# Moments of six layer norms taken batch by batch in the stage in front, and the norm's scaling split between VectorE and GpSimd

## What was changed

A helper takes the moments of the four tiles of a batch, and five stages (stacked attention, quantised, wide attention, channel mixing, experts) call it behind their adds to x. In four of them VectorE calls it right behind the batch's last add; in the stacked attention at unit 13 of the quad whose unit 11 has the last add, and behind the add for the last batch. It is called when the stage's output is x, so for the norms before L1x, L1f, L2x, L2f, L3x and L3f (the first). Those norm stages skip their own moments. Where no gain is given, VectorE then scales six of eight tiles and GpSimd two, and ScalarE none. Other norms are as before. The moments are written to a small tensor and copied to mean_var, which now lives over all stages behind the first block.

```diff
+def tile_moments(nc, dve, C, tile, n):
+    dve.drain()
+    for i in range(n):
+        nc.vector.bn_stats(C.stats[:, i, :], C.x[:, tile + i, :])
+    dve.drain()
+    for i in range(n):
+        nc.vector.bn_aggr(C.batch_mv[:, i, :], C.stats[:, i, :])
+    dve.drain()
+    nc.vector.tensor_copy(C.mv[:, bass.ds(tile, n), :], C.batch_mv[:])
...
 # norm_stage
-    OF_DVE = (0, 1, 4, 5) if gain is None else tuple(range(GT))
-    OF_ACT = (2, 6, 7) if gain is None else tuple(range(GT)) if both else ()
-    OF_POOL = (3,) if gain is None else ()
+    taken, C.moments_taken = C.moments_taken and src is C.x, False
+    OF_DVE = tuple(range(GT)) if gain is not None else (0, 1, 2, 4, 5, 6) if taken else (0, 1, 4, 5)
+    OF_ACT = (tuple(range(GT)) if both else ()) if gain is not None else () if taken else (2, 6, 7)
+    OF_POOL = () if gain is not None else (3, 7) if taken else (3,)
...
                 def moments(g):
+                    if taken:
+                        return
...
                 def root(g):
-                    act.wait_ge(var_ready, g + 1)
+                    if not taken:
+                        act.wait_ge(var_ready, g + 1)
...
 # wide attention, add_output
                                                 ALU.add).then_inc(out_taken, 1)
+                    tile_moments(nc, dve, C, b * QT, QT)
...
 # channel mixing, and in the same way the quantised stage
                             nc.vector.tensor_tensor(x_tile, x_tile, gated[:], ALU.add)
                             dve.drain()
+                        tile_moments(nc, dve, C, b * QT, QT)
...
 # stacked attention, pieces
                         if u == 11:
                             add_output(b - 1, 3)
+                        if u == 13 and res is C.x:
+                            tile_moments(nc, dve, C, (b - 1) * QT, QT)
...
                 for t in range(QT):
                     add_output(B - 1, t)
+                if res is C.x:
+                    tile_moments(nc, dve, C, (B - 1) * QT, QT)
...
 # experts, per batch
                     ins.then_inc(added, 1)
-
+                    if out is None:
+                        tile_moments(nc, dve, C, b * QT, QT)
```

More of the change, by code:

```diff
@@ L49, in __init__ @@
         self.zeros = sb("zeros", [P, D])
+        self.mv = self.stats = None
+        self.moments_taken = False
         self.eps = sb("eps", [P, 2])
@@ L142, in sb @@
             return ctx.enter_context(nc.sbuf_tensor(f"{name}_{uid}", shape, dt))
-        stats = sb("stats", [P, 2, GT, 6])
-        mv = sb("mean_var", [P, TILES, 2])
+        stats = sb("group_stats", [P, 2, GT, 6])
+        mv = sb("mean_var", [P, TILES, 2]) if C.mv is None else C.mv
         square, std, rstd = sb("mean_square", [P, TILES]), sb("std", [P, TILES]), sb("rstd", [P, TILES])
@@ L774, in _ @@
                 add_output(B - 1)
+    C.moments_taken = True
     C.end_stage()
@@ L2721, in _ @@
                     add_output(B - 1, t)
+                if res is C.x:
+                    tile_moments(nc, dve, C, (B - 1) * QT, QT)
+    C.moments_taken = res is C.x
     C.end_stage()
@@ L3019, in _ @@
                     ins.then_inc(added, 1)
+                    if out is None:
+                        tile_moments(nc, dve, C, b * QT, QT)
+    C.moments_taken = out is None
     C.end_stage()
@@ L3095, in build @@
         for name in stages or steps:
+            if name != "L0x" and C.mv is None:
+                C.mv = ctx.enter_context(nc.sbuf_tensor("mean_var", [P, TILES, 2], F32))
+                C.batch_mv = ctx.enter_context(nc.sbuf_tensor("batch_mean_var", [P, QT, 2], F32))
+                C.stats = ctx.enter_context(nc.sbuf_tensor("tile_stats", [P, QT, 6], F32))
             steps[name]()
```

## What the kernel has to compute

```python
def _layernorm(x, axis=-1, eps=1e-05):
    m = jnp.mean(x, axis=axis, keepdims=True)
    v = jnp.var(x, axis=axis, keepdims=True)
    return (x - m) / jnp.sqrt(v + eps)
...
x = x + L0_xattn(ctx, ctx, _layernorm(x), ...)   # deformable attention
x = x + L0_ffn(_layernorm(x), ...)               # sparse experts
x = x + L1_xattn(_layernorm(x), ctx, ...)        # stacked attention, 16 heads
x = x + L1_ffn(_layernorm(x), ...)               # quantised feed forward
x = x + L2_xattn(_layernorm(x), ctx, ...)        # wide attention
x = x + L2_ffn(_layernorm(x), ...)               # channel mixing
x = x + L3_xattn(_layernorm(x), ctx, ...)        # stacked attention
x = x + L3_ffn(_layernorm(x), g1, g2, ...)       # inside: two RMS norms with gains, attention, experts
```

## Where the time went without the edit

| what | before |
|---|---|
| time, median of 3 runs | 6180.14 us (6169.9 to 6185.45) |
| the profiled execution's own time | 6178.89 us |
| its span | 6177.1 us, mean granted TensorE clock 0.894 |
| busy: PE, DVE, ACT, POOL | 4875.7, 3651.1, 2148.2, 1948.9 us |
| norm stage before the L3 cross attention, first bn_stats to the end of the last copy | 4340.89 to 4367.42 us |
| norm stage before the L3 feed forward, the same | 5008.34 to 5042.68 us |

### Its profile

The page is one execution under the profiler, slowest core; times in us unless marked ns, Lnnn a source line. Parts: engine busy times, 40 slices in busy tenths (PEclk is TensorE's granted clock), DMA queues, the critical chain, the costliest instruction groups (busy, mean ns, idle before and its releaser), DMA issues. The chain is left out here.

```text
span 6177.1 us, 85869 instructions
## 1 busy us (share of the span) xinstructions
PE 4875.7 (79%) x26588; PEld 2475.3 (40%) x26588; DVE 3651.1 (59%) x7125; ACT 2148.2 (35%) x3809; POOL 1948.9 (32%) x1730
## 2 busy tenths in 40 slices
PE   6888888864958998469999999985699968888323
PEld 4555555532743333234444444433233334444212
DVE  4877777771026665756666666665566655555612
ACT  3222222211324655233333333331365543444000
POOL 2666666652231110003334333430211101110044
PEclk7999999976978999779999999998799989999666
DMA  3433333322633221000000000000222212221026
GB/s 101 125 85 87 86 86 86 83 67 83 200 116 75 65 64 41 14 27 1 1 0 0 0 0 0 0 6 0 59 70 62 66 43 58 62 65 38 1 97 134
DMA packets 267796, 348.11 MB, mean 56 GB/s; under 512 B 109288, under 2 KB 192362, under 8 KB 262444
## 3 DMA queue, kind: packets, MB, share of 16 engines
q1 hardware_dynamic: 226860, 250.92, 15.1%
q0 software_dynamic: 40704, 94.24, 5.6%
HBM read 252.99 MB, written 90.70 MB: 56 GB/s over the span
## 5 line engine op out<-in xcount | busy, mean ns | idle before, releaser
L2697 DVE TENSOR_REDUCE neg_max<-ps_scores 128x1 f32<-128x512 f32 (+3 forms) x1536 | 917.1, 621 | 576.4 <-PE ps_scores L2341 316.3
L2567 ACT ACTIVATE exps<-ps_scores_T 128x512 f32<-128x512 f32 (+3 forms) x1536 | 798.0, 543 | 867.6 <-PE ps_scores_T L2356 506.5
L1556 POOL DMA_INDIRECT gathered<-kv_table,row_index x768 | 795.1, 1035 | 502.0 <-issue 233.3
L2341 PE MATMUL ps_scores<-k_stack,q_stack 96*128 96x512 bf16 (+4 forms) x1536 | 571.4, 373 | 117.4 <-DVE neg_max L2697 89.0
L1751 PE MATMUL ps_picked<-ctx_T,kv_parts 128*64 128x512 bf16 x5376 | 613.2, 383 | 11.1 <-DVE ctx_T L1949 6.0
L731 DVE TENSOR_TENSOR exps<-ps_scores_T,max_spread 128x1024 f32<-128x1024 f32 x256 | 313.3, 1224 | 505.9 <-PE ps_scores_T L511 440.3
L2356 PE MATMUL ps_scores_T<-q_stack,k_stack 98*128 98x512 bf16 (+4 forms) x1536 | 555.0, 363 | 52.3 <-DMA q_stack<-max_parts 24.7
L1949 DVE TENSOR_SCALAR ctx_T<-index_all,key_numbers 128x1024 bf16<-128x1024 f16 x896 | 382.5, 489 | 198.4 <-PE ps_picked L1751 152.7
L651 ACT ACTIVATE exps<-exps 128x1024 f32<-128x1024 f32 x256 | 270.5, 1057 | 448.2 <-DVE exps L731 448.2
L1751 PEld LDWEIGHTS ps_picked<-ctx_T,kv_parts 128*64 128x64 bf16 x5376 | 293.9, 111 | 309.8 <-issue 43.8
L438 POOL TENSOR_TENSOR total<-total,exps 128x1024 f32<-128x1024 f32 x128 | 300.8, 2350 | 297.0 <-ACT exps L651 297.0
(11 more groups left out here) (451 smaller groups left out, 8098.6 us busy)
## 6 DMA issues: line engine op xcount, KB each, us to landing
index_all<-index_rows SPq DMA_DIRECT2D x224, 256.0 KB, 3.2
q_parts_dram<-q_parts SPq DMA_DIRECT2D x144, 128.0 KB
k_parts_dram<-k_parts SPq DMA_DIRECT2D x144, 128.0 KB
q_stack<-q_parts_dram SPq DMA_DIRECT2D x96, 192.0 KB
k_stack<-k_parts_dram SPq DMA_DIRECT2D x96, 192.0 KB
kv_table<-kv_rows SPq DMA_DIRECT2D x128, 128.0 KB
gathered<-kv_table,row_index POOLq DMA_INDIRECT x768
q_stack<-q_parts_dram SPq DMA_DIRECT2D x96, 128.0 KB
```

The lines of the kernel that those rows point to most:

```text
L1556: nc.gpsimd.indirect_dma_start(got[x][:, t, n - pen[hp], h, :], None, table[u][hp // 2], bass.IndirectOffsetOnAxis(ap=row_idx[u][:, t, hp, ...
L2341: ins = nc.tensor.matmul(ps_s[u % 2][:, :keys(t)], stack["q"][c][:MAX_ROW, hh, t * P:(t + 1) * P], stack["k"][c][:MAX_ROW, hh, :keys(t)], ...
L2567: nc.scalar.activation(exps[i % 2][:, h, q0:], ps_t[u % 2][:, q0:], ACT.Exp).then_inc(exp_done, 1)
L2697: nc.vector.tensor_reduce(neg_max[ahead[1] % 2][:, u:u + 1], ps_s[u % 2][:, :keys(t)], AX_X, ALU.max, negate=True).then_inc(maxed, 1)
```

## A guess before measuring

VectorE was taken to set the end of six norm stages; their 58 us gain less 53 us not hidden in the stages in front meant the time barely moves, 6175 us, range 6145 to 6195 us.

## On the chip

The edit hardly moved the run time (+0.31%).

The changed kernel takes 6193.73 us (6186.36 to 6198.4, 13 runs) against 6176.89 us (13 runs): a ratio of 1.0031, 95% interval 1.0023 to 1.0039, so 17 us slower. Its profiled execution took 6190.96 us with a span of 6189.2 us, 12.1 us longer than the one before.

The account below looks back on a forecast made before the run.

Parts of the forecast that it names:

- 58 us that six norms would give back: Six norm stages: five plain norms save about 10.5 us each, 53 us, and the norm with gain may save 5 us.
- 53 us that the stages in front would pay: Stages taking moments: 18 us in each exposed stage, last batch plus collisions in attentions, last batch only in the experts.
- A plain norm: Norm without gain: 1.6 us to the first root, four groups of 2.9 us, last transpose and copy about 3 us.
- the norm with gain: Norm that keeps ScalarE's eight scalings a group: may save 5 us.
- The two exposed stages: Channel mixing and quantised stage, where VectorE's next work waits: all eight batches counted, 18 us each.
- A batch's moments: VectorE in the stages in front: half of a group's moments, 1.7 us, with drains and a copy about 2.2 us.
- its way to a slower end: Stacked attentions pay for every batch, 2 x 18 us, and TensorE's longer gaps in two exposed stages cost clock: about 6205 us.
- mostly hidden: Wide and stacked attentions, by TensorE's and VectorE's busy times: only the last batch, 2.2 us, plus collisions in the stacked ones.
- about 6 in each stacked one: Each of the two stacked attentions: 2.2 us for the last batch and about 4 us of collisions.
- The last batch: End of the attention and expert stages: the last batch's moments are paid, 2.2 us in the attentions.

## Afterwards

### Why the prediction missed the direction

The prediction added two sums: 58 us that six norms would give back, and 53 us that the stages in front would pay, so that the time would barely move, 6175 us. Measured were 6193.73 us against 6176.89 us: inside the range given (6145 to 6195), by 1 us, but a real loss of 0.31%. By the traces the norms gave 5 us less than summed and the stages cost 15 us more, so the two errors added up.

**The main cause.** Taking the moments (mean and variance of each token) lengthens the stages that carry them by more than the norms shorten. With the moments taken but unused the kernel was 67 us slower than before; with the shortened norms but no moments taken it was 44 us faster; the difference, 23 us, is about the 17 us of the change. In the traces the six norms give back 52.9 us and the six stages grow by 68.1 us. More than half of that, 38.5 us, lies in the quantised stage and the channel mixing, where VectorE holds up the next batch. With the moments left in the norms behind these two, the kernel took 6174.22 us, a ratio of 1.0001 to the kernel before (0.9987 to 1.0014): the loss was gone. It was not faster either, since the other four stages took back 34 of the 39 us that their norms gave.

**The norm sum was nearly right, but for one norm.** A plain norm was put at 16 us and took 15.6; the norm with gain was to save 5 us and saved 6.5. One of the five plain norms failed: that before the wide attention saved 3.2 us and not 10.5. The prediction's sum went by VectorE and had no term for GpSimd. There GpSimd began 9.1 us after the root was inverted: it had run an all-reduce in the stage before, and its first ordinary instruction came only in the norm. With one small ordinary instruction put behind that all-reduce this norm took 14.3 us in place of 22.4.

**The two exposed stages were named rightly.** A batch's moments were put at 2.2 us, all eight batches exposed, 18 us a stage. A batch took 2.2 us; the quantised stage grew by 16.7 us and the channel mixing by 21.8. The 4 us beyond is TensorE, busy 107.8 in place of 103.4 us with the same matmuls: its eight waits for VectorE's mixing grew from 61.4 to 76.2 us together, and the mean granted clock fell from 0.82 to 0.79 of 2.4 GHz, so more of the stage ran at 1.2 GHz. With no moments taken busy time and clock both went back, to 102.3 us and 0.82. The prediction had this only as part of its way to a slower end.

**The term that failed in the price is the three attentions.** They were called mostly hidden: 2.2 us in the wide attention and about 6 in each stacked one. They grew by 9.4, 10.4 and 9.5 us in the traces. The wide attention is the clear miss, and its busy shares misled: VectorE was busy for 61% of it, but a burst of 2.2 us behind an add holds back one shift and one row maximum, and TensorE's next scores wait for these. TensorE's weight loads waited 11.3 us for the row maxima in place of 6.3, and a batch took 172.1 us in place of 171.3. The last batch, 2.2 us, is exposed in all the stages, as forecast. Together the moments cost the wide attention some 7 of its 9.4 us. The other 2 lie in its opening, where the granted clock was 0.83 in the first 60 us in place of 0.89. The moments alone do not do that: with them taken but unused it was 0.91 there, the batches were as long as in the changed kernel (172.0 us), and the stage grew by 3.4 us only.

**What stays open.** How much of the stacked attentions' growth is the moments' is not shown. In the traces of the five kernels that take moments there, the first took 646.3 to 649.9 us and the second 647.0 to 651.9; in the two that take none, 638.0 and 641.3, and 640.9 and 644.6. So they do cost time, but set against the run without moments the changed kernel's are only 7.0 and 5.8 us longer, about the 6 us that were forecast. One batch of a stacked attention lasts mostly between 72.2 and 75.2 us, the longer ones at a lower mean granted clock (0.95 against 0.98) where no moments are taken; why an execution gets more of the longer ones was not tried, nor why the clock differs in the opening of the wide attention.

**The second half of the change is no part of the loss.** With the moments taken in front and the scaling shared as before, the kernel was slower still, 1.0066 times the kernel before (1.0049 to 1.0083).

### What to carry to other kernels

Work that moves from a short stage into the stage in front of it is only free where the engine that takes it has nothing waiting at that very place: read there, row by row, what the engine does next and who waits for it, and not its busy share over the stage. Multiply what is exposed by the number of batches before setting it against a gain that comes once. When a norm is shortened, look what the longer one had been hiding, such as the 9 us that GpSimd took here before its first ordinary instruction.

### What the runs showed of the hardware

In these runs GpSimd took 7.2 to 9.9 us to begin its first ordinary instruction after a partition_all_reduce, shown as idle time that nothing releases. From its configuration instruction (2592.4 us) to its first tensor_scalar it was 7.2 us under the quantised stage, and 9.5 us (from 2719.1 us) in the norm, where 4 MB of weights were being loaded at the same time (whether that is the difference was not tried); in the kernel before it was 9.9 us, most of it under VectorE's moments. In each of these traces the configuration instruction stands directly ahead of the first ordinary instruction, so an early small one hid the wait. That new code is loaded in this time is argued and not seen in the trace. The Trainium skill, "GPSIMD Engine Reference", section "Instruction dispatch", puts the code load of the first call to a freshly loaded GpSimd kernel at about 6 us and says that no instruction in the profile shows it. The trace has a wait of this kind, also without an instruction of its own, but longer, 7.2 us and more, and on the way back to ordinary arithmetic.
